# Releasing the attention product on the quotients, in place of GpSimd's depthwise sum

**Profiler page.** One profiled execution on the slowest core, in us unless ns is written; L12 is line 12 of the kernel. 1 busy time (PEld: TensorE's weight loads), 2 busy tenths in 40 slices (PEclk: granted clock), 3 DMA queues, 4 the chain that ended last, 5 costly groups with the idle time before them and its releaser, 6 DMA issues.

```text
span 4278.5 us, 94152 instructions
## 1 busy us (share of the span) xinstructions
PE 3613.9 (84%) x26496; PEld 2725.6 (64%) x26496; DVE 2916.5 (68%) x7633; ACT 2882.6 (67%) x8141; POOL 1394.2 (33%) x1317
## 2 busy tenths in 40 slices
PE   0478898988889888898988889888898988889897
PEld 0265666757567575666757567675666757567686
DVE  6465767667576775867667576775857668585756
ACT  2366776767667676766767667676766767677675
POOL 0442522325143242513325143242513325142301
PEclk9989999999999999999999999999999999999999
DMA  4434434344443434444344442434444343432412
GB/s 161 135 95 149 131 116 126 109 131 126 132 132 95 139 107 140 131 122 123 112 126 126 141 135 89 135 116 129 130 131 121 105 132 118 150 111 81 129 40 69
DMA packets 558467, 516.39 MB, mean 121 GB/s; under 512 B 97296, under 2 KB 491664, under 8 KB 557712
## 3 DMA queue, kind: packets, MB, share of 16 engines
q1 hardware_dynamic: 557968, 510.53, 39.5%
HBM read 351.02 MB, written 134.22 MB: 113 GB/s over the span
## 4 chain that ended last, share of the span: by engine, by line
PE 58%; DVE 14%; issue 12%; ACT 9%; POOL 4%; DVEq 1%; DMA 1%; SPq 1%; ACTq 0%; POOLq 0%
PE VAB L1264 17%; PE F L1283 8%; PE VAB L1283 6%; PE F L1322 5%; PE T L1294 4%; PE PP L1361 4%; PE VAB L1322 4%; PE VAB L1342 4%; PE SM L1361 4%; POOL XR L528 4%; DVE XR L883 2%; ACT V L1119 2%; DVE WK L830 2%; ACT WK L1085 2%; ACT WK L1079 2%
## 5 line engine op out<-in xcount | busy, mean ns | idle before, releaser
L1283 PE MATMUL F<-WQ,XHL 128*128 128x256 f16 x6144 | 833.0, 277 | 45.7 <-DVE XR L792 13.7
L1264 PE MATMUL VAB<-WK,BD 128*128 128x512 f16 x3072 | 725.4, 396 | 106.2 <-DMA BD<-RHL 55.2
L528 POOL TENSOR_TENSOR XR<-XR,V 128x512 f32<-128x512 f32 x256 | 326.9, 1277 | 1334.0 <-DVE XR L883 1334.0
L1079 ACT ACTIVATE WK<-F,SCAL 128x256 f32<-128x256 f32 x1024 | 474.4, 469 | 396.0 <-DVE F L809 395.2
L511 POOL TENSOR_TENSOR WK<-XP,WK 128x1122 f16<-128x1122 f32 x128 | 289.8, 2265 | 1253.5 <-DVE WK L775 1253.5
L1283 PEld LDWEIGHTS F<-WQ,XHL 128*128 128x128 f16 (+1 forms) x6144 | 609.4, 100 | 131.3 <-issue 54.6
L1264 PEld LDWEIGHTS VAB<-WK,BD 128*128 128x128 f16 x3072 | 302.7, 101 | 495.5 <-issue 89.2
L1085 ACT ACTIVATE WK<-WK,SCAL 128x256 f32<-128x256 f32 x1024 | 513.1, 508 | 76.1 <-DVE WK L815 73.2
L1342 PE MATMUL VAB<-KVS,VT 128*128 128x132 f32 x2048 | 296.2, 289 | 197.6 <-POOL XR L528 197.5
L809 DVE TENSOR_TENSOR F<-F,FL 128x512 f32<-128x512 f32 x512 | 355.7, 695 | 108.4 <-PE F L1285 102.7
L1283 PE MATMUL VAB<-WQ,XHL 128*128 128x256 f16 x3072 | 407.0, 273 | 0.0
(11 more groups left out here) (185 smaller groups left out, 7242.5 us busy)
## 6 DMA issues: line engine op xcount, KB each, us to landing
XR<-xr SPq DMA_DIRECT2D x256, 512.0 KB, 4.9
XP<-xp SPq DMA_DIRECT2D x128, 561.0 KB, 3.8
x<-XR SPq DMA_DIRECT2D x512, 128.0 KB, 2.1
XP<-x SPq DMA_DIRECT2D x256, 256.0 KB, 3.3
XR<-x SPq DMA_DIRECT2D x256, 256.0 KB, 3.3
out<-XR SPq DMA_DIRECT2D x256, 256.0 KB, 3.1
BD<-RHL SPq DMA_DIRECT2D x256, 96.0 KB, 2.3
XHL<-toeplitz SPq DMA_DIRECT2D x2, 3072.0 KB, 12.9
```

The source lines that it names most:

```text
L528: g_.tensor_tensor(o, o, fm, ALU.add).then_inc(o_rdy, 2)
L1079: a.activation(K2[:, p, ts], F[p][:, ts], ACT.Square, scale=inv_a, accum_out=S2[:, 2 * p + t:2 * p + t + 1]).then_inc(f_sq, 1)
L1264: ins = t_.matmul(VA[q], BD[:, j, HALVES * wa + h, sx, P * sy:P * (sy + 1)], SG[:, g % 3, xa, 16 * q + sy:16 * q + sy + 16, sx:sx + 32], s ...
L1283: t_.matmul(o, XHL[:, xa, h, at], WQ[:, wa, h, c0:c0 + C], start=(k == 0), stop=False)
```

**Starting point.**

- time, median of 3: 4282.75 us (4277.91 to 4284.51)
- profiled execution: 4280.34 us, span 4278.5 us
- PE / DVE / ACT / POOL busy: 84% / 68% / 67% / 33%
- L528, GpSimd's depthwise sum: x256, 1277 ns each
- L1342, attention product: x2048, 289 ns each, 197.6 us idle before
- L883, quotients: XR from VAB and Z, two per pair

**Computes.**

```python
q, k, v = (split_heads(q), split_heads(k), split_heads(v))
z = 1.0 / (jnp.einsum('bic,bc->bi', q, k.sum(axis=1)) + 1e-06)
kv_state = jnp.einsum('bjc,bjd->bcd', k, v)
out = jnp.einsum('bic,bcd->bid', q, kv_state) * z[..., None]
fm = v.transpose(0, 2, 1).reshape(B * nh, hd, num, num)
fm = lax.conv_general_dilated(fm, dwc_w, window_strides=(1, 1), padding=[(KERNEL_SIZE // 2, KERNEL_SIZE // 2)] * 2, dimension_numbers=('NCHW', 'OIHW', 'NCHW'), feature_group_count=hd) + dwc_b[None, :, None, None]
fm = fm.reshape(B * nh, hd, N).transpose(0, 2, 1)
out = out + fm
out = out.reshape(B, nh, N, hd).transpose(0, 2, 1, 3).reshape(B, N, C)
out = out @ Wproj.T + bproj
```

**Change tried.** TensorE's attention product no longer waits for o_rdy, which GpSimd's sum of the pair before counts up by two. It waits for z_rdy, which VectorE counts up four times for each pair: after the offset, after the inverse and after each of the two quotients. z_rdy gets an offset of 4 (Z_CR) at the start so that the waited value stays positive, and the three other waits on z_rdy are raised by it. The transposition of the output still waits for o_rdy; no instruction but the waits and one semaphore increment at the start differs.

```diff
--- before.py
+++ after.py
@@ -215,7 +215,7 @@
 
         X1_CR, MAX_CR, CUBE_CR, USED_CR, SIX_CR = 2, 2, 2, 2, 4
         VLO_CR, FM_CR, O_CR, OL_CR, Y_CR = 2, 4, 2, 2, 2
-        AT_CR, OUT_CR, QT_CR = 1, 1, 1
+        AT_CR, OUT_CR, QT_CR, Z_CR = 1, 1, 1, 4
         N_W = 15
         Y_OUT = 16 * HALVES
         X1_IN = 16 * 4
@@ -521,7 +521,7 @@
 
             def add_depthwise(b, u, p):
                 m = b * PAIRS + 2 * u + p
-                pool.wait_ge(z_rdy, 4 * m + 4)
+                pool.wait_ge(z_rdy, 4 * m + 4 + Z_CR)
                 carry(pool)
                 o = O[:, p, :].rearrange("p (t c e) -> p t c e", t=2, c=HD)
                 fm = FM[:, :, bass.ds((u * TPU + 2 * p) * HEADS, 2 * HEADS)].rearrange("p c (t e) -> p t c e", t=2)
@@ -579,7 +579,7 @@
                     setup(v.memset(XY[:, 1 - k, :, t:t + 1], value))
 
             for s, n in ((x1_rdy, X1_CR), (f_max, MAX_CR), (f_cube, CUBE_CR), (v_lo, VLO_CR), (o_rdy, O_CR),
-                         (ol_rdy, OL_CR), (cube_used, USED_CR),
+                         (ol_rdy, OL_CR), (cube_used, USED_CR), (z_rdy, Z_CR),
                          (y_rdy, Y_CR), (attn_full, AT_CR), (qt_rdy, QT_CR)):
                 dve.sem_inc(s, n)
             dve.wait_ge(w_in, 16 * N_W)
@@ -870,7 +870,7 @@
 
             def inverses(b, u, p):
                 m = b * PAIRS + 2 * u + p
-                dve.wait_ge(z_rdy, 4 * m + 1)
+                dve.wait_ge(z_rdy, 4 * m + 1 + Z_CR)
                 v.reciprocal(Z[:, :, :], Z[:, :, :]).then_inc(z_rdy, 1)
 
             def quotients(b, u, p, first):
@@ -878,7 +878,7 @@
                 m = b * PAIRS + 2 * u + p
                 if first:
                     dve.wait_ge(x1_out[0], 2 * X1_IN * (b + 2))
-                dve.wait_ge(z_rdy, 4 * m + 2)
+                dve.wait_ge(z_rdy, 4 * m + 2 + Z_CR)
                 for t in range(2):
                     v.tensor_tensor(O[:, p, t * C:(t + 1) * C].rearrange("p (c h f) -> p h c f", c=HD, h=HALVES),
                                     VA[t][:, HPH:HPH + C].rearrange("p (h c f) -> p h c f", h=HALVES, c=HD),
@@ -1336,7 +1336,7 @@
 
             def attention(b, u, p):
                 pe.wait_ge(qt_rdy, b * PAIRS + 2 * u + p + 1 + QT_CR)
-                pe.wait_ge(o_rdy, 2 * (b * PAIRS + 2 * u + p) + O_CR)
+                pe.wait_ge(z_rdy, 4 * (b * PAIRS + 2 * u + p) + Z_CR)
                 for t in range(2):
                     for h in range(HALVES):
                         ins = t_.matmul(VA[t][:, h * KVC:(h + 1) * KVC], QT[:, p, h, t * P:(t + 1) * P],
```

**Predicted.** The prediction took the query stage to be bounded by a loop through several engines, including GpSimd's sum. Steady units (54 us) plus first units and last image (33 us) made 87 us: 4282.75 to about 4196 us, range 4145 to 4232.

**Outcome.** The edit saved 2.5% of the run time.

The changed kernel takes 4168.14 us (median), the kernel before 4282.51 us: ratio 0.9745, 95% interval 0.9726 to 0.9763, or 114 us less (medians of four executions each). The profiled executions differ by the same amount, 4278.5 - 4164.4 = 114.1 us of span.

A forecast was written before the change was run, and what follows sets the result against it.

The forecast's parts named there:

- only the odd pairs matter: Query stage, TensorE: the odd pair's attention product waits for GpSimd's sum of the even pair; 133 waits, 197.5 us together.
- the wait would not be handed on: Transposition of the output: reads the same sum, but was held unlikely to wait, as 1.28 us run beside attention and output products.
- The strongest way to no gain: Transposition of the output comes up before the sum is done, sums slowed by overlap: about 4295 us; chance of slower 0.02.
- some of the 1.4 us would be lost to the next limit, ScalarE's order: Steady unit: attention starts 1.4 us earlier, but ScalarE's copy follows work hanging on VectorE; about 0.65 us comes back.
- the rest of the 1.4 us: Steady unit: what is left of the 1.4 us after about 0.65 us is given back; TensorE idles for it.
- The size of that term: Steady unit: about 0.65 us given back, from ScalarE's copy idling 0.66 us for TensorE; 54 us in all.
- The number of steady units: Query stage: some 5.5 steady units in each of 15 images, for 54 us.
- The other terms: First units of each image and the last image: 1.0 to 1.4 us each, some 33 us more.

**Why the prediction was right, and where terms were mis-sized.**

**The main cause.** Before the change, once in each of the 128 units, TensorE's attention product of the odd pair stood behind GpSimd's depthwise sum of the even pair: quotients until 445.63, sum from 445.81 for 1.28 us, attention at 447.14. That wait lay on the loop that sets a unit's length, 10.87 us. With the wait moved to the quotients, the attention product starts as soon as they end and the sum runs beside it: the unit takes 9.96 us, and 4282.5 us became 4168.1 us; the forecast was 4196 us, in a range of 4145 to 4232 us. Two runs show that the sum's duration lay on that loop before the change and not after it. With the sum halved in the kernel before, it took 0.54 us less and so did the unit, and the kernel 62 us less (ratio 0.985). With the sum halved in the changed kernel, nothing moved (4165.4 us, its ratio to the kernel before 0.974, as without the halving; units of 9.95 us).

**That only the odd pairs matter: right.** The prediction counted one wait in a unit. With the release moved for the even pairs alone, the kernel took 4279.4 us (ratio 0.9991, interval 0.9982 to 1.0001), and TensorE still waited 196.0 us for the sum, 128 times.

**That the wait would not be handed on: right.** The strongest way to no gain was that the transposition of the output would wait for the same sum. In the changed kernel it waits 4.4 us in all, and its weight loads 8.2 us, against the 197.5 us that the attention product had waited. In a steady unit the sum ends at 452.94, and the transposition that reads it starts at 455.52.

**That some of the 1.4 us would be lost to the next limit, ScalarE's order: right in the mechanism.** The prediction said that TensorE's start, 1.4 us earlier (the sum and one hand-over between engines), would give only part back, since ScalarE's copy of the transposed output stands behind work that hangs on VectorE. In the changed kernel that copy has no idle time before it, VectorE's L899 waits 0.86 us for it, and the unit fell by 0.92 us, not by 1.4. With a third of the output products taken from TensorE the steady unit stayed at 9.95 us, so TensorE's own work is not the cap. With ScalarE's scaling of the next image's input cut to a quarter of its columns in every second step, the unit fell from 9.96 to 9.83 us in the changed kernel and stayed at 10.87 us in the kernel before: the scaling became part of the loop through the change. It fell no further because the next limit lies 0.13 us below: VectorE's L809 waits for the end of TensorE's projection. The prediction also had TensorE idle for the rest of the 1.4 us. That held in part: by the records its idle time in the unit went from 1.42 to 0.23 us (9.46 us busy of 10.88, then 9.73 of 9.96). Part of the rest went into the output products: the second six started 1.61 us behind the first six, where it was 1.30 us before.

**The size of that term: too small, 0.65 us forecast and 0.92 us measured in a steady unit.** It was read as the idle time of ScalarE's copy before the change, with the end of the accumulator read that stands before the copy (450.72) as its earliest start. Two things were left out of it. First, the record of that read overlaps the next instruction's: in the changed kernel the read ends at 456.36 + 0.20 = 456.56 and the copy starts at 456.45. Taken start to start, from ScalarE's last sixth power to the copy, the distance was 451.37 - 450.12 = 1.25 us and became 456.45 - 455.96 = 0.49 us, so the copy had 0.76 us to spare and not 0.65. Second, VectorE's step that reads the next projection (L809) also waited for TensorE before: it started 0.81 us behind VectorE's step before it (L899), and with TensorE early it starts 0.67 us behind, which is 0.14 us more. 0.76 + 0.14 = 0.90 us of the 0.92 are explained so. The sum fell 27 us short (87 us forecast, 114 us measured). The 0.27 us missed are 20 us in the 75 steady units. The number of steady units works the other way by 5 us: 5.5 in an image were reckoned with, five are clean.

**The other terms.** For the first units and the last image 33 us were forecast, without the number of units behind it; the first distances and the last image gave 20.7 + 9.9 = 30.6 us, about 1.4 us a unit, nearly the whole of the removed wait. For the last image a run bears on why: with a third of the output products left out, its units fell from 9.39 to 8.96 us, so there TensorE lies on the loop that closes.

**Not forecast at all: 14 us, most of them the clock's.** The stretch up to the first output product became 3.2 us shorter (426.4 to 423.2 us), but it also took 423.6 us in the kernel before with only ScalarE's later scaling cut, which does not touch it, so this can't be put down to the change. The other 11 us came at the ends of images. From the start of an image's seventh unit to the next image, the changed kernel took 189.9 or 190.0 us in each of the first 13 images; the kernel before took 191.2 to 191.5 us in the seven in which TensorE's granted clock was at half some 14.5 us into this stretch (0.57 over 4 us, six matmuls in 1.46 us in place of 0.83), and 189.9 or 190.2 us in the other six. These 13 images make 10.7 of the 11.1 us. So some 10 us of the 114 go with where the clock fell in the profiled executions and are no part of the mechanism that was forecast; why it fell there in one kernel and not in the other is open. The terms together: 20 us from the size, 5 us less from the number of steady units, 2 us less from the other terms and 14 us not forecast make the 27 us that were missed.

**On the record of the sum.** The Trainium skill, in the page Perfetto Trace Analysis, section GPSIMD Engine Instruction, advises to treat a GpSimd instruction's span in a profile as unreliable. In this case the record could be used: it fell by 0.54 us when the elements of the sum were halved, and the unit, measured on TensorE, fell by the same 0.54 us.

**What to carry to other kernels.**

A wait on the last reader of a buffer should name that reader, not a later step that happens to follow it; the time given back is at most that step's duration and one hand-over between engines, each time the wait lies on the closing loop (here 0.92 us of 1.4 us, as another loop closed next), and the step's other readers must have slack (here the sum was done before the transposition came). To size the gain, go round each loop that would close next and take start-to-start distances between instructions of one engine, not ends of records, which overlap; and check which waits at its joints would vanish as well. Where the loop after that lies 0.13 us below, as here, making a member of the closing one shorter gains no more than that.

**What was not expected of the hardware.**

With ScalarE's scaling shortened in the changed kernel, the steady units got shorter by 0.13 us and the profiled execution longer by 18.1 us, as TensorE's granted clock was at half in other and more stretches at the ends of images: 0.79 and 0.84 in two windows of 8 us where the changed kernel had 1.00, with six output products at 2.55 us in place of 1.47. In both kernels TensorE had been idle for the same 3.46 us shortly before. A small shift of the work in time thus moved the clock's falls onto or off the path; what decides that was not tried. The kernel before shows the same within one execution: its images differ by up to 1.6 us at their ends, and the longer ones are those with the fall some 14.5 us after the start of the seventh unit. Where it fell at the very start of that unit, the unit took 0.8 us more, and the whole stretch to the next image did not. The mean granted clock alone tells little of this: with only the even pairs released early it was 0.978, in the kernel before 0.971, and the times were 4279.4 and 4282.4 us.

GpSimd's sum of half of the elements took 0.74 us where the whole took 1.28 us. If its time grows evenly with the elements, which two sizes can't show, 0.2 us of each (2 x 0.74 - 1.28) does not depend on the size.
